# Loading two FFN weights in halves and starting their absolute sums on the first half

### Which function is being tuned?

```python
def ternarize_weights(w):
    gamma = jnp.mean(jnp.abs(w))
    return jnp.sign(jnp.round(w / (gamma + EPS))) * gamma

def bitlinear(x, w):
    xn = layer_norm(x)
    x_hat = xn + (absmax_quant(xn) - xn)
    w_hat = w + (ternarize_weights(w) - w)
    return jnp.einsum('bsd,od->bso', x_hat, w_hat)

def ffn(x, w_fc, w_proj):              # w_fc 1024x256, w_proj 256x1024
    h = gelu(bitlinear(x, w_fc))
    return bitlinear(h, w_proj)

x = x + 0.5 * ffn(layernorm(x), w_fc, w_proj)
x = x + mamba(layernorm(x))
x = x + 0.5 * ffn(layernorm(x), w_fc, w_proj)
```

### Which lines change?

w_fc and w_proj are each loaded by two transfers with a semaphore each. ScalarE takes the signs of w_fc's k-block 0 on its landing, then the absolute sum of the first 512 columns of k-block 1, then that block's signs in four pieces. VectorE does its subtraction `rest(0)` first, sums k-block 0 on its landing, and then the last 512 columns of k-block 1. For w_proj ScalarE sums row blocks 0 to 3 on the first landing and 4 and 5 on the second, VectorE sums 6 and 7 (before: ScalarE 0 to 4, VectorE 5 to 7). The partial sums are now three columns. TensorE takes up the sum of w_proj ahead of the last FFN block of the first token half, and runs one warm matmul fewer.

```diff
-ABS_ACT = 5
+ABS_ACT = 6
@@ SyncE
-            sp.dma_start(flat(w_fc_raw), w_fc).then_inc(l_fc, 16)
-            sp.dma_start(flat(w_proj_raw), w_proj).then_inc(l_proj, 16)
+            for h in range(2):
+                part = slice(h * HID, (h + 1) * HID)
+                sp.dma_start(flat(w_fc_raw)[:, part], w_fc[:, part]).then_inc(l_fc[h], 16)
+            for h in range(2):
+                part = slice(h * PAIRS * DM, (h + 1) * PAIRS * DM)
+                sp.dma_start(flat(w_proj_raw)[:, part], w_proj[:, part]).then_inc(l_proj[h], 16)
@@ ScalarE
-            def fc_sign(j):
-                cols = slice(2 * j * P, 2 * (j + 1) * P)
-                nc.scalar.activation(w_fc_sign[:, :, cols], w_fc_raw[:, :, cols], ACT.Sign).then_inc(s_sign, 1)
+            def fc_sign(k, cols):
+                nc.scalar.activation(w_fc_sign[:, k, cols], w_fc_raw[:, k, cols], ACT.Sign).then_inc(s_sign, 1)
...
-            act.wait_ge(l_fc, 16)
-            nc.scalar.activation(w_fc_mag[:, 0, :], w_fc_raw[:, 0, :], ACT.Abs, accum_out=fc_abs[:, 0:1]).then_inc(s_abs, 1)
+            act.wait_ge(l_fc[0], 16)
+            fc_sign(0, slice(0, HID))
+            act.wait_ge(l_fc[1], 16)
+            nc.scalar.activation(w_fc_mag[:, 1, 0:HID // 2], w_fc_raw[:, 1, 0:HID // 2], ACT.Abs, accum_out=fc_abs[:, 0:1]).then_inc(s_abs, 1)
             for j in range(PAIRS):
-                fc_sign(j)
-            act.wait_ge(l_proj, 16)
-            nc.scalar.activation(w_proj_mag[:, 0:ABS_ACT, :], w_proj_raw[:, 0:ABS_ACT, :], ACT.Abs, accum_out=proj_abs[:, 0:1]).then_inc(s_abs2, 1)
+                fc_sign(1, slice(2 * j * P, 2 * (j + 1) * P))
+            for h, rows in enumerate((slice(0, PAIRS), slice(PAIRS, ABS_ACT))):
+                act.wait_ge(l_proj[h], 16)
+                nc.scalar.activation(w_proj_mag[:, rows, :], w_proj_raw[:, rows, :], ACT.Abs, accum_out=proj_abs[:, h:h + 1]).then_inc(s_abs2, 1)
@@ VectorE
-            dve.wait_ge(l_fc, 16)
-            magnitude(w_fc_mag[:, 1, :], w_fc_raw[:, 1, :], fc_abs[:, 1:2], s_abs)
             rest(0)
+            dve.wait_ge(l_fc[0], 16)
+            magnitude(w_fc_mag[:, 0, :], w_fc_raw[:, 0, :], fc_abs[:, 1:2], s_abs)
+            dve.wait_ge(l_fc[1], 16)
+            magnitude(w_fc_mag[:, 1, HID // 2:HID], w_fc_raw[:, 1, HID // 2:HID], fc_abs[:, 2:3], s_abs)
             threshold(fc_s, s_tot, s_red, s_thr, 0)
...
-                dve.wait_ge(s_sign, j + 1)
+                dve.wait_ge(s_sign, j + 2)
...
-            dve.wait_ge(l_proj, 16)
-            magnitude(w_proj_mag[:, ABS_ACT:KG, :], w_proj_raw[:, ABS_ACT:KG, :], proj_abs[:, 1:2], s_abs2)
+            dve.wait_ge(l_proj[1], 16)
+            magnitude(w_proj_mag[:, ABS_ACT:KG, :], w_proj_raw[:, ABS_ACT:KG, :], proj_abs[:, 2:3], s_abs2)
@@ TensorE
-            pe.wait_ge(l_fc, 16)
-            warm(3)
-            pe.wait_ge(s_abs, 2)
-            nc.tensor.matmul(ps_tot[:, 0:2], ones_sb[:, :], fc_abs[:, :], start=True, stop=True).then_inc(s_tot, 1)
+            pe.wait_ge(l_fc[1], 16)
+            warm(2)
+            pe.wait_ge(s_abs, 3)
+            nc.tensor.matmul(ps_tot[:, 0:3], ones_sb[:, :], fc_abs[:, :], start=True, stop=True).then_inc(s_tot, 1)
             warm(4)
-            for j in range(PAIRS):
+            for j in range(PAIRS - 1):
                 hidden(0, j)
-            pe.wait_ge(s_abs2, 2)
-            nc.tensor.matmul(ps_tot[:, 4:6], ones_sb[:, :], proj_abs[:, :], start=True, stop=True).then_inc(s_tot2, 1)
+            pe.wait_ge(s_abs2, 3)
+            nc.tensor.matmul(ps_tot[:, 4:7], ones_sb[:, :], proj_abs[:, :], start=True, stop=True).then_inc(s_tot2, 1)
+            hidden(0, PAIRS - 1)
             hidden(1, 0)
```

More of the change, by code:

```diff
@@ L97, in macaron_kernel @@
         d_sb, norm_w_sb = field["d_rep"], field["norm_w"]
-        fc_abs, proj_abs = sb("fc_abs", [P, 2]), sb("proj_abs", [P, 2])
+        fc_abs, proj_abs = sb("fc_abs", [P, 3]), sb("proj_abs", [P, 3])
         fc_s, proj_s = sb("fc_s", [P, 11]), sb("proj_s", [P, 6])
@@ L163, in macaron_kernel @@
         l_front = [sem(f"l_front{h}") for h in range(2)]
-        l_fc, l_proj, l_win, l_tail = sem("l_fc"), sem("l_proj"), sem("l_win"), sem("l_tail")
+        l_fc, l_proj = [[sem(f"{n}{h}") for h in range(2)] for n in ("l_fc", "l_proj")]
+        l_win, l_tail = sem("l_win"), sem("l_tail")
         s_ones, s_consts, s_probe = sem("s_ones"), sem("s_consts"), sem("s_probe")
@@ L656, in threshold @@
                 dve.wait_ge(tot, 1)
-                nc.vector.tensor_reduce(s[:, 0:1], ps_tot[:, at:at + 2], axis=AX.X, op=ALU.add).then_inc(red, 1)
+                nc.vector.tensor_reduce(s[:, 0:1], ps_tot[:, at:at + 3], axis=AX.X, op=ALU.add).then_inc(red, 1)
                 dve.wait_ge(red, 1)
```

### Where does the old version spend its time?

How to read it: one execution, slowest core, us unless ns; L and a number is a source line. 1 busy time by engine, 2 the same in 40 slices (tenths; PEclk the granted TensorE clock), 3 DMA queues, 4 the chain that set the end, 5 groups by cost and what they waited for, 6 DMA issues and landing times. The chain is left out here.

```text
span 116.2 us, 1732 instructions; the slowest of 8 cores (114.5 to 116.2 us)
## 1 busy us (share of the span) xinstructions
PE 98.5 (85%) x582; PEld 65.8 (57%) x582; DVE 86.4 (74%) x219; ACT 64.8 (56%) x122; POOL 23.8 (20%) x38
## 2 busy tenths in 40 slices
PE   5986897999978979999999987899949799999400
PEld 1341585788856848844534252736628588888300
DVE  0564999878979699999947899798593756299740
ACT  4126999957942856899868142242228566754000
POOL 2140000002032440042330444450222120012200
PEclk9999999999999999999999999999999999999975
DMA  3999997000000000000000000000000000001130
GB/s 84 232 262 306 322 313 241 6 6 3 3 0 6 0 0 0 0 0 0 0 0 0 0 0 6 0 3 0 0 0 0 0 6 0 0 0 41 58 97 8
DMA packets 1453, 5.81 MB, mean 50 GB/s; under 512 B 160, under 2 KB 672, under 8 KB 928
## 3 DMA queue, kind: packets, MB, share of 16 engines
q1 hardware_dynamic: 1440, 5.66, 16.6%
HBM read 5.13 MB, written 0.52 MB: 49 GB/s over the span
## 5 line engine op out<-in xcount | busy, mean ns | idle before, releaser
L605 DVE SCALAR_TENSOR_TENSOR g_parts<-g,fc_s,g_parts 128x512 f16<-128x512 f32 x16 | 11.8, 748 | 3.9 <-ACT g_parts L365 3.8
L360 ACT ACTIVATE g<-ps_a,fc_s 128x512 f32<-128x512 f32 x14 | 9.5, 683 | 7.0 <-PE ps_a L966 7.0
L964 PE MATMUL ps_a<-xhi,w_fc_tern 128*128 128x256 f16 x56 | 12.8, 273 | 0.5 <-DVE w_fc_tern L680 0.5
L966 PE MATMUL ps_a<-xlo,w_fc_tern 128*128 128x256 f16 x56 | 12.8, 272 | 0.0
L365 ACT ACTIVATE g_parts<-g,fc_s 128x512 f16<-128x512 f32 x16 | 11.5, 723 | 0.5
L1008 PE MATMUL ps_q<-ones_f 128*128 128x512 f16 x31 | 9.9, 472 | 2.0 <-POOL w_proj_tern L269 1.3
L280 POOL TENSOR_TENSOR g_rstd<-g_eps,neg_half 128x2 f32<-128x2 f32 x4 | 3.2, 801 | 37.3 <-DVE g_eps L629 37.3
L275 POOL TENSOR_TENSOR xrstd<-xvar,neg_half 128x2 f32<-128x2 f32 x6 | 5.1, 855 | 20.0 <-DVE xvar L584 20.0
L996 PE MATMUL ps_p<-w_proj_tern,g_parts 128*128 128x257 f16 x64 | 8.4, 274 | 0.0
L996 PE MATMUL ps_q<-w_proj_tern,g_parts 128*128 128x257 f16 x64 | 8.4, 274 | 0.0
L1180 PE MATMUL ps_c<-tail_sb,ygT 128*128 128x256 f32 x32 | 7.9, 389 | 0.0
(11 more groups left out here) (189 smaller groups left out, 224.3 us busy)
## 6 DMA issues: line engine op xcount, KB each, us to landing
w_in_raw<-in_w_in SPq DMA_DIRECT2D x1, 1344.0 KB, 15.6
tail_sb<-in_tail SPq DMA_DIRECT2D x1, 1042.0 KB, 18.2
w_fc_raw<-in_w_fc SPq DMA_DIRECT2D x1, 1024.0 KB, 8.7
w_proj_raw<-in_w_proj SPq DMA_DIRECT2D x1, 1024.0 KB, 11.7
out<-x SPq DMA_DIRECT2D x4, 128.0 KB, 2.3
front_sb<-in_front SPq DMA_DIRECT2D x1, 320.0 KB, 3.4
front_sb<-in_front SPq DMA_DIRECT2D x1, 256.0 KB, 3.5
```

What stands on the lines that cost most here:

```text
L360: nc.scalar.activation(g[:, i % 3, :], hidden_bank(r, j), ACT.Gelu, scale=fc_scale).then_inc(s_gelu, 1)
L605: nc.vector.scalar_tensor_tensor(pair_view(glo, r, j), halves(g[:, i % 3, :]), g_scale, pair_view(ghi, r, j), ALU.mult, ALU.subtract).then ...
L964: nc.tensor.matmul(bank[:, b * HALF:(b + 1) * HALF], w_fc_tern[:, k, cols], xhi[STAGE[u]][:, k, tok], start=(k == 0), stop=False)
L966: last = nc.tensor.matmul(bank[:, b * HALF:(b + 1) * HALF], w_fc_tern[:, k, cols], xlo[STAGE[u]][:, k, tok], start=False, stop=(k == KX - 1))
```

### How fast was the old version?

| what | us |
|---|---|
| median of 3 runs (lowest, highest) | 118.27 (117.97, 118.31) |
| time of the profiled execution | 118.03 |
| its span, slowest core (all cores 114.5 to 116.2) | 116.2 |
| TensorE busy | 98.5 (85%) |
| VectorE busy | 86.4 (74%) |
| ScalarE busy | 64.8 (56%) |
| 0 to 10.3 us: VectorE, ScalarE busy | 3.56, 2.99 |
| 10.3 to 13.4 us: VectorE, ScalarE busy | 3.00, 3.08 |
| 13.4 to 17.2 us: VectorE, ScalarE busy | 3.74, 3.56 |

### What was expected?

The prediction took the first 18 us, w_fc's landing and the chain behind it, to bound the kernel, with w_proj's chain keeping up. Both gain about 0.45 us: 118.27 - 0.45 = 117.8 us, range 117.2 to 118.5.

### What happened to the run time?

About level: a run takes 0.39% more time than it did.

The changed kernel took 118.49 us (median of 20 runs, 117.93 to 119.20), the kernel before 118.08 us (median of 20 runs); the ratio is 1.0039 with a 95% interval of 1.0020 to 1.0058. The change made the kernel slower by 0.4%.

What follows compares the result with a forecast made beforehand.

Steps and rivals of the forecast that it cites:

- What bounds the first stage: First 18 us: everything later hangs on w_fc's landing, sums, threshold and ternary blocks; w_proj's chain must keep up.
- When the halves land: Weight loads: w_fc's first half lands near 8.5 us; its second half's sum ends near 11.05 instead of 11.5.
- The rival: Weight loads: twice the transfers land a last half 0.9 us or more later, giving 118.75 us; slower overall 0.17.
- the forecast gain of 0.45: Both weight chains gain about 0.45 us, taken instead of 0.6, and it passes to the kernel's end.
- What the shorter work gains: Behind w_fc's last landing 512 columns remain, half of 1.22 us; w_proj's threshold follows 0.5 to 0.6 us sooner.
- The added ScalarE work: ScalarE's extra instructions and accumulator reads, about 0.4 us, fall into its waits.
- Nothing later waits for a transfer: After the first stage: no later step waits for a transfer, so the gain should pass to the end.

### Why was the prediction wrong?

The prediction was 117.8 us, 0.45 us below the 118.27 of the kernel before then on record; measured were 0.41 us slower (118.49 against 118.08). The main cause of the slower time: with the weights in column halves, so with rows of 4 KB instead of 8, w_proj is complete about 1 us later (ScalarE takes up its last part at 14.64 us instead of 13.61, average of eight cores), ScalarE's queue that starts there carries the rest of the kernel, and of that 1.03 us the change gives back only 0.64. With the transfers halved alone, and all compute as before, the kernel took 118.40 us against 117.53 (ratio 1.0086); with one transfer per weight that reads each 8 KB row as two pieces of 4 KB, 119.14 against 118.28 (ratio 1.0061).

- **What bounds the first stage.** The prediction took w_fc (landing, sum, threshold, ternary blocks) for the chain on which everything hangs, and w_proj for a second one that must keep up. It was the other way round. In the kernel before the first Gelu starts exactly when ScalarE has read out its sum of w_proj (15.07 us on core 7, taken up at 13.79), and from that start to the last residual additions it is 95.71 to 95.73 us on all eight cores. How much slack w_fc had is shown where the first Gelu was moved ahead of the second part of that sum and waited for TensorE alone: there it started 2.03 us after the first ternary block of w_fc on cores 0 and 1 (12.59 and 14.62, 11.91 and 13.94). Core 7 of the kernel before started that block at 12.45 and would have been ready for the Gelu at 12.45 + 2.03 = 14.48, so 0.59 us ahead of the actual one; over the eight cores this slack is 0.32 to 0.66 us. By this estimate even a clean gain of 0.45 us on w_fc, with w_proj as it was, would have been worth nothing. With the w_fc part alone the kernel was 0.49% slower (118.03 against 117.53 us), its first Gelu again directly behind the sum of w_proj.
- **When the halves land.** This step failed most: the prediction left each weight's last landing where it was and only put a first half ahead of it. The first half of w_fc did come early (8.11 us on average, 8.5 forecast). But the last landing moved, w_fc's from 10.17 to 10.58 us and w_proj's from 13.59 to 14.62 on average. Each transfer raises its semaphore sixteen times, and its users wait for the last; from the first to the last of w_proj's sixteen increments it was 1.77 us before and 3.50 after, while their mean moved by 0.54 us. With one transfer per weight in pieces of 4 KB the same spread grew from 1.90 to 3.50 us and the mean moved by only 0.17, so the smaller pieces alone let the parts of a transfer end further apart. A share of the bytes was no measure for that last part. By the stretches of all cores (sum of GB/s times us up to the take-up, average), the kernel before had received about 3.2 MB when w_proj was complete and the changed one about 3.4 MB, while tokens and both weights are 2.7 MB: more of the later w_in was already in. That the last half of w_proj is issued later (at 3.05 us instead of 2.10 on core 0) is not the cause to look for: with the single transfers in pieces it was issued at 2.31 and landed as late.
- **The rival.** The prediction's way to the other side, a last half later by 0.9 us or more, is what happened (1.03 us for w_proj). Its price was 0.48 us over the time before, and 0.41 were measured. The prediction gave 0.17 to all slower outcomes together. That the number came so close is in part luck: 0.48 is about 0.9 less the forecast gain of 0.45, while the traces have 1.03 less 0.64, and on w_proj's chain alone.
- **What the shorter work gains.** Right in size: 0.69 instead of 1.22 us on VectorE behind w_fc, 0.63 instead of 1.27 us on ScalarE behind w_proj. With the same halved transfers the new order of work took the ratio from 1.0086 to 1.0039, about 0.55 us, beside the 0.45 us forecast. The added ScalarE work (125 instructions instead of 122, 64.8 us busy in both) did fall into waits.
- **Nothing later waits for a transfer.** This held: the distance from the first Gelu to the last additions is 95.64 us after and 95.72 before.

The Trainium skill, "Perfetto Trace Analysis", DMA Optimizations, says that splitting transfers may let work start sooner if the DMA engines are generally idle. Here the trace had them at a share of 0.98 to 1.07 in each 2 us from 7 to 15 us on core 7, so that condition did not hold. This load stood in the trace before the change, and the prediction did not use it.

Open stays why the parts of a transfer in 4 KB pieces end further apart, and whether the 256 bytes between the pieces had a share in it. That the second transfer adds to the delay is not seen: the last landing of w_proj came 1.03 us later with two transfers and 1.08 with one in pieces, each against the kernel before.

### What carries over to other kernels?

Where a queue of loads keeps the DMA engines busy, as here at a share near 1, do not count on a split to bring the last byte sooner; here it brought it 1.03 us later. So price the split by the last landing, in a run with the transfers alone. Find the landing on the path by looking which engine starts an instruction in the same instant on all cores as another one ends; here the long wait (2.25 us of VectorE for w_fc) had slack behind it, and the short one (0.23 us of ScalarE for w_proj) had none. Work can be taken out from behind a landing (0.64 us here), but keep the size of the rows that are moved while doing it.

### What did the runs show of the hardware that was not expected?

**Two neighbouring cores share their reading unequally.** In the changed kernel the DMA rates of cores 0 and 1 from 7 to 11 us (stretches; last number GB/s, the one before it the DMA share):

```profile
core 0: us, PE busy (x) PEld busy (x) DVE busy (x) ACT busy (x) POOL busy (x), PEclk, DMA share, GB/s
7.00:9.00 2.00, 2.00 (x13) 1.29 (x12) 0.95 (x4) 0.69 (x2) 0.38 (x1) 1.00 0.90 164
9.00:11.00 2.00, 0.73 (x4) 0.12 (x2) 1.77 (x3) 1.44 (x2) 0.00 (x0) 1.00 0.88 156
...
core 1: us, PE busy (x) PEld busy (x) DVE busy (x) ACT busy (x) POOL busy (x), PEclk, DMA share, GB/s
7.00:9.00 2.00, 1.44 (x10) 1.08 (x11) 1.36 (x4) 0.69 (x2) 0.39 (x1) 1.00 0.92 324
9.00:11.00 2.00, 1.34 (x6) 0.23 (x4) 1.98 (x5) 2.00 (x5) 0.00 (x0) 1.00 1.04 410
```

From 9 to 11 us cores 2 and 3 had 166 and 419, cores 5 and 4 had 184 and 390; before, cores 0 and 1 had 258 and 250 there. The engines are busy either way, so on the core with the low rate a packet takes longer. With only the transfers halved it came again, with core 0 at the high rate (354) and core 1 at the low one (164). In the single transfers of 4 KB pieces it did not come (at most 60 GB/s apart), nor with the weights cut by partitions (at most 64), so it goes with two transfers per weight by columns. In the changed kernel cores 0, 2 and 5, at the low rate, took up the last part of w_proj at 15.33, 15.04 and 15.01 us, their neighbours 1, 3 and 4 at 14.36, 14.36 and 13.89. What the unequal shares cost the kernel by themselves no run separates. The Trainium skill, "HBM Reference", Specifications (TRN2), says that the two cores of a pair share the bandwidth of one memory domain. Whether that shared limit sets these rates is not shown: cores 0 and 1 together moved 566 GB/s from 9 to 11 us (508 before) but 708 from 13 to 15 us, each core's stretch counted from its own start, and no run here had a core of a pair idle.

**Behind a wait for w_fc TensorE's clock was halved on some cores.** On core 3 of the kernel before, traced on the chip of the 4 KB pieces, TensorE waited for w_fc (first line), and afterwards its matmuls took 0.42 us instead of 0.27. Timeline, then stretches with the granted clock:

```profile
10.89 0.82 PE L1008 MATMUL ps_q<-ones_f 128*128 128x512 f16 x3 [1.50 <-DMA w_fc_raw<-in_w_fc]
...
14.28 0.42 PE L964 MATMUL ps_a<-xhi,w_fc_tern 128*128 128x256 f16 x1
```

```profile
10.00:12.00 2.00, 0.82 (x3) 0.21 (x3) 1.13 (x1) 1.13 (x3) 0.00 (x0) 1.00 1.03 330
12.00:14.00 2.00, 1.79 (x7) 0.68 (x8) 1.93 (x9) 2.00 (x5) 0.00 (x0) 0.72 1.00 328
14.00:16.30 2.30, 2.30 (x12) 1.57 (x12) 2.30 (x6) 1.79 (x4) 0.00 (x0) 0.50 0.98 309
```

The granted clock fell to 0.50 (1.2 of 2.4 GHz) until about 16.3 us, the first Gelu then waited for TensorE (0.51 us) and started at 15.86, and the core's last additions came at 112.14 where the seven others had 110.07 to 110.93. From the take-up of w_proj to the last additions it was 98.14 us on this core and 96.95 to 97.00 on the seven others. Two cores of the 4 KB pieces had it too, and three with the weights cut by partitions, where the first Gelu was still 1.27 us behind w_proj and nothing was lost by it; none had it in the profiled executions of the result above. Other cores waited for w_fc as long and kept the full clock (core 0 of the changed kernel 1.72 us), so the wait goes before the fall but is not shown to be enough for it.
